# The residual x of a GRU kernel's output stage, added on TensorE through an identity matrix instead of on GpSimd

### What does this kernel compute?

```python
# x: (8, 192, 128, 128) fp32; GRU width D = 64; y = x + conv(groupnorm32(x))
def _scan_direction(x, Wi, bi, W_ih, W_hh, b_ih, b_hh, Wo, bo, transpose, reverse):
    ...
    seq = xs.reshape(b * A, T, c) @ Wi.T + bi
    hs = _gru_scan(seq, W_ih, W_hh, b_ih, b_hh)    # r, z sigmoid; n tanh(xn + r*hn); h = (1-z)*n + z*h
    out = hs @ Wo.T + bo
...
return (right + down + left + up) / 4.0             # the four scan directions
...
x = x + _L0_conv_ref(_gn(x), ...)
```

### What was edited?

For the units of the first half, the x tile is multiplied by a 64x64 identity and accumulated into the same PSUM bank as the `Wo` product, on the two quadrants that the unit's `Wo` product leaves free. The x of units 0 and 2 is for this loaded into the other half of the partitions. ScalarE's eviction with bias goes straight into `xf`, from which it is stored; `y` and GpSimd's add are gone. Each unit now has crossed products (in the middle of the step) and straight ones (at its end). The identity is built at the start: GpSimd fills zeros and ones, and ScalarE's queue writes the zeros to DRAM, the ones on the diagonal, and loads it back twice.

```diff
@@ load_x_again
                 for unit, a, lanes, channels in OUT_PARTS:
+                    if 3 * n + unit < N_ACT and unit != 1:
+                        lanes = HIGH if lanes == LOW else LOW
                     sp.dma_start(xf[lanes, k % XFS, unit, :], x_px[2 * (g - 1) + a, channels, px])\
@@ gpsimd
+            pool.memset(ident[:], 0.0)
+            pool.memset(ones[:], 1.0).then_inc(ident_zeroed, 1)
...
-            def add_x(g, u):
...
-                pool.wait_ge(unit_biased, biased)
-                pool.wait_ge(xf_loaded[k % XFS], 96 * (k // XFS + 1))
-                to = xf[:, k % XFS, u % 3, :]
-                pool.tensor_tensor(to, to, y[:, (biased - 1) % 2, :], ALU.add).then_inc(unit_added, 1)
...
-                    if g > 0 and t in unit_at and unit_at[t] < N_ACT:
-                        add_x(g, unit_at[t])
@@ scalar
+            act.wait_ge(ident_zeroed, 1)
+            act.dma_start(ident_dram, ident[LOW, :]).then_inc(ident_written, 16)
+            act.wait_ge(ident_written, 16)
+            diagonal = ident_dram.rearrange("a b -> (a b)")[0:D * D:D + 1].rearrange("(a o) -> a o", o=1)
+            act.dma_start(diagonal, ones[LOW, :], allow_slow_non_contiguous=True).then_inc(ident_written, 16)
+            act.wait_ge(ident_written, 32)
+            for lanes in (LOW, HIGH):
+                act.dma_start(ident[lanes, :], ident_dram).then_inc(ident_loaded, 16)
@@ add_bias
                 act.wait_ge(unit_ready, UNITS * (g - 1) + u + 1)
-                if k >= 2:
-                    act.wait_ge(unit_added, k - 1)
                 bias = bo_high if u % 3 == 2 else bo_low
-                act.activation(y[:, k % 2, :], unit_ps[:, :], ACT.Identity, bias=bias[:, 0:1])\
-                   .then_inc(unit_biased, 1)
+                act.activation(xf[:, k % XFS, u % 3, :], unit_ps[:, :], ACT.Identity, bias=bias[:, 0:1])\
+                   .then_inc(unit_added, 1)
@@ tensor
-                    pe.wait_ge(unit_biased, units_by_act(g, u))
+                    pe.wait_ge(unit_added, units_by_act(g, u))
...
+            def crossed_half(g, u, side):
                 if side == 0:
                     unit_begins(g, u)
                 if u % 3 == 1:
+                    px = sums(g, u, side)
+                    pe.matmul(natural(unit_ps[HIGH], side), wo_a[LOW, HIGH], px[LOW], start=side == 0,
+                              stop=u >= N_ACT, skip_group_check=True)
+                    last = pe.matmul(natural(unit_ps[LOW], side), wo_b[HIGH, LOW], px[HIGH], start=side == 0,
+                                     stop=u >= N_ACT, skip_group_check=True)
+                else:
+                    px = unit_x(g, u, side)
+                    pe.matmul(natural(unit_ps[HIGH], side), ident[LOW, :], px[LOW], start=side == 0, stop=False,
                               skip_group_check=True)
+                    last = pe.matmul(natural(unit_ps[LOW], side), ident[HIGH, :], px[HIGH], start=side == 0,
+                                     stop=False, skip_group_check=True)
+                if side == 1:
+                    last.then_inc(unit_ready if u >= N_ACT else unit_begun, 1)
+
+            def straight_half(g, u, side):
+                first = u >= N_ACT
+                if side == 0:
+                    if first:
+                        unit_begins(g, u)
+                    else:
+                        pe.wait_ge(unit_begun, units_by_act(g, u) + 1)
+                if u % 3 == 1:
+                    px = unit_x(g, u, side)
+                    weights = (ident, ident)
+                    columns_of = (slice(0, D), slice(0, D))
                 else:
+                    px = sums(g, u, side)
+                    weights = (wo_a, wo_b) if u % 3 == 0 else (wo_c, wo_c)
+                    columns_of = (LOW, HIGH)
...
+            def unit_x(g, u, side):
+                k = TILES * (g - 1) + u // 3
+                pe.wait_ge(xf_loaded[k % XFS], 96 * (k // XFS + 1))
+                return natural(xf[:, k % XFS, u % 3, :], side)
@@ scan
-                    crossed = u is not None and u % 3 == 1
-                    straight = u is not None and u % 3 != 1
+                    crossed = u is not None and (u < N_ACT or u % 3 == 1)
+                    straight = u is not None and (u < N_ACT or u % 3 != 1)
```

More of the change, by code:

```diff
@@ L61, in gru_scan_2d_kernel @@
     seq_next = nc.dram_tensor("seq_next", [P, NB, HH, BW], fp32).ap()
+    ident_dram = nc.dram_tensor("ident_dram", [D, D], fp32).ap()
     hsum_last = [nc.dram_tensor(f"hsum_last{i}", [P, NB, HH, BW], fp32).ap() for i in range(2)]
@@ L132, in gru_scan_2d_kernel @@
         work = sb("work", [P, WSLOTS * XW])
-        y = sb("y", [P, 2, TILE])
+        ident = sb("ident", [P, D])
+        ones = sb("ones", [P, 1])
         bn = sb("bn", [P, 2, NSTAT * 6])
@@ L210, in gru_scan_2d_kernel @@
         unit_ready = sem("unit_ready")
-        unit_biased = sem("unit_biased")
+        unit_begun = sem("unit_begun")
+        ident_zeroed = sem("ident_zeroed")
+        ident_written = sem("ident_written")
+        ident_loaded = sem("ident_loaded")
         unit_added = sem("unit_added")
@@ L472, in add_h @@
                 pool.tensor_tensor(px, px, as_pair(h[:, c, t % 2, :], c), ALU.add).then_inc(h_added[c], 1)
-            def add_x(g, u):
-                k = TILES * (g - 1) + u // 3
-                biased = units_by_act(g, u) + 1
-                pool.wait_ge(unit_biased, biased)
-                pool.wait_ge(xf_loaded[k % XFS], 96 * (k // XFS + 1))
-                to = xf[:, k % XFS, u % 3, :]
-                pool.tensor_tensor(to, to, y[:, (biased - 1) % 2, :], ALU.add).then_inc(unit_added, 1)
             for g in range(PAIRS):
@@ L558, in add_bias @@
             def add_bias(g, u):
-                k = units_by_act(g, u)
+                k = TILES * (g - 1) + u // 3
                 act.wait_ge(unit_ready, UNITS * (g - 1) + u + 1)
-                if k >= 2:
-                    act.wait_ge(unit_added, k - 1)
                 bias = bo_high if u % 3 == 2 else bo_low
-                act.activation(y[:, k % 2, :], unit_ps[:, :], ACT.Identity, bias=bias[:, 0:1])\
-                   .then_inc(unit_biased, 1)
+                act.activation(xf[:, k % XFS, u % 3, :], unit_ps[:, :], ACT.Identity, bias=bias[:, 0:1])\
+                   .then_inc(unit_added, 1)
             def gate_r(g, t, c):
@@ L694, in sums @@
                 return columns(hs[:, k % 2, :, rows_among_eight(finish_tile_of[u // 3]), :], side)
-            def unit_half(g, u, side):
+            def crossed_half(g, u, side):
                 if side == 0:
                     unit_begins(g, u)
-                px = sums(g, u, side)
                 if u % 3 == 1:
-                    pe.matmul(natural(unit_ps[HIGH], side), wo_a[LOW, HIGH], px[LOW], start=side == 0, stop=True,
-                              skip_group_check=True)
-                    last = pe.matmul(natural(unit_ps[LOW], side), wo_b[HIGH, LOW], px[HIGH], start=side == 0,
-                                     stop=True, skip_group_check=True)
-                else:
[L709 to L713, removed]
+                    px = sums(g, u, side)
[6 more added lines that the diff above has]
+                    pe.matmul(natural(unit_ps[HIGH], side), ident[LOW, :], px[LOW], start=side == 0, stop=False,
+                              skip_group_check=True)
+                    last = pe.matmul(natural(unit_ps[LOW], side), ident[HIGH, :], px[HIGH], start=side == 0,
+                                     stop=False, skip_group_check=True)
+                if side == 1:
+                    last.then_inc(unit_ready if u >= N_ACT else unit_begun, 1)
@@ new lines, in straight_half @@
+            def straight_half(g, u, side):
[9 more added lines that the diff above has]
+                    columns_of = (slice(0, D), slice(0, D))
+                else:
+                    px = sums(g, u, side)
+                    weights = (wo_a, wo_b) if u % 3 == 0 else (wo_c, wo_c)
+                    columns_of = (LOW, HIGH)
+                pe.matmul(natural(unit_ps[LOW], side), weights[0][LOW, columns_of[0]], px[LOW],
+                          start=first and side == 0, stop=True, skip_group_check=True)
+                last = pe.matmul(natural(unit_ps[HIGH], side), weights[1][HIGH, columns_of[1]], px[HIGH],
+                                 start=first and side == 0, stop=True, skip_group_check=True)
@@ L759, in scan @@
                     pe.wait_ge(seq_written, TILES)
+                    pe.wait_ge(ident_loaded, 32)
                 else:
@@ L781, in scan @@
                     if crossed:
-                        unit_half(g, u, 0)
+                        crossed_half(g, u, 0)
                     h_n(g, t, 1)
@@ L786, in scan @@
                     if crossed:
-                        unit_half(g, u, 1)
+                        crossed_half(g, u, 1)
                     if t + 1 < T:
@@ L793, in scan @@
                     if straight:
```

(4 more changed lines are left out.)

### Where does the old version spend its time?

The page is one execution under the profiler, slowest core; times in us unless marked ns, Lnnn a source line. Parts: engine busy times, 40 slices in busy tenths (PEclk is TensorE's granted clock), DMA queues, the critical chain, the costliest instruction groups (busy, mean ns, idle before and its releaser), DMA issues.

```text
span 2622.9 us, 77416 instructions
## 1 busy us (share of the span) xinstructions
PE 2248.0 (86%) x29248; PEld 1384.9 (53%) x29248; DVE 2063.9 (79%) x4910; ACT 1601.1 (61%) x3374; POOL 1718.6 (66%) x2268
## 2 busy tenths in 40 slices
PE   0679999899978888999978888899978888999976
PEld 0345555555545555555545555555545555555564
DVE  7229999777769999787869999888867777889854
ACT  0236666666657777666657777666657777666600
POOL 2016666667768888566658888666668999666600
PEclk9999999999989999999989999999999999999999
DMA  9983333246757775689976776589974543345299
GB/s 359 272 202 98 92 98 86 78 139 205 250 179 220 209 209 160 171 246 273 314 249 175 212 216 187 137 245 288 295 257 104 135 124 99 102 121 128 60 378 390
DMA packets 331027, 509.04 MB, mean 194 GB/s; under 512 B 36384, under 2 KB 145312, under 8 KB 329888
## 3 DMA queue, kind: packets, MB, share of 16 engines
q1 hardware_dynamic: 313248, 478.28, 62.6%
q10 hardware_dynamic: 17408, 25.80, 2.6%
HBM read 352.95 MB, written 150.99 MB: 192 GB/s over the span
## 4 chain that ended last, share of the span: by engine, by line
PE 28%; POOL 26%; DVE 14%; issue 12%; ACT 11%; DMA 4%; SPq 4%; POOLq 0%; DVEq 0%
PE bank L740 15%; POOL hsum L472 9%; POOL v L464 9%; POOL work L481 8%; PE bank L720 5%; DVE r L859 5%; ACT bank L578 4%; PE bank L677 4%; DMA work<-x 4%; ACT z L574 3%; SPq L320 3%; ACT r L570 3%; DVE bank L864 3%; DVE h L873 3%; DVE r L854 2%
## 5 line engine op out<-in xcount | busy, mean ns | idle before, releaser
L740 PE MATMUL bank<-h,wh 64*64 64x256 f32 x6144 | 1512.2, 385 | 163.2 <-DVE h L873 162.6
L720 PE MATMUL bank<-seq,wx 64*64 64x256 f32 x6144 | 1556.5, 386 | 65.4 <-DMA seq<-seq_next 22.1
L722 PE MATMUL bank<-seq,wx 64*64 64x256 f32 x6144 | 1557.4, 386 | 0.0
L741 PE MATMUL bank<-h,wh 64*64 64x256 f32 x6144 | 1520.7, 387 | 0.0
L464 POOL TENSOR_TENSOR v<-z,h 128x256 f32<-128x256 f32 x1024 | 739.9, 729 | 611.7 <-ACT z L574 609.3
L740 PEld LDWEIGHTS bank<-h,wh 64*64 64x64 f32 x6144 | 732.5, 133 | 575.0 <-PE bank L722 339.5
L720 PEld LDWEIGHTS bank<-seq,wx 64*64 64x64 f32 x6144 | 740.9, 133 | 381.8 <-DVE r L859 226.3
L472 POOL TENSOR_TENSOR hsum<-hsum,h 128x256 f32<-128x256 f32 x1024 | 750.7, 733 | 129.7 <-DVE h L873 109.4
L854 DVE SCALAR_TENSOR_TENSOR r<-bank,bhh,r 128x256 f32<-128x256 f32 x1024 | 490.7, 479 | 332.3 <-ACT r L570 279.5
L722 PEld LDWEIGHTS bank<-seq,wx 64*64 64x64 f32 x6144 | 740.1, 133 | 20.6
L741 PEld LDWEIGHTS bank<-h,wh 64*64 64x64 f32 x6144 | 733.8, 133 | 0.0
(11 more groups left out here) (88 smaller groups left out, 2092.4 us busy)
## 6 DMA issues: line engine op xcount, KB each, us to landing
work<-x SPq DMA_DIRECT2D x832, 128.0 KB, 3.8
work<-x SPq DMA_DIRECT2D x192, 384.0 KB, 4.1
out<-work SPq DMA_DIRECT2D x576, 128.0 KB, 2.4
work<-x SPq DMA_DIRECT2D x128, 512.0 KB, 5.3
work<-x SPq DMA_DIRECT2D x32, 768.0 KB, 6.6
seq_next<-work SPq DMA_DIRECT2D x48, 512.0 KB, 5.8
work<-hsum_last SPq DMA_DIRECT2D x48, 512.0 KB, 5.7
seq<-x SPq DMA_DIRECT2D x32, 512.0 KB, 14.3
```

The lines of the kernel that those rows point to most:

```text
L720: pe.matmul(as_pair(ps[LOW, :], c), wx[HIGH, gate, :], px[HIGH], start=start, stop=False, skip_group_check=True)
L722: return pe.matmul(as_pair(ps[HIGH, :], c), wx[LOW, gate, :], px[LOW], start=start, stop=False, skip_group_check=True)
L740: pe.matmul(ps[LOW, 0:N2], wh[LOW, gate, :], state[LOW], start=start, stop=True, skip_group_check=True)
L741: return pe.matmul(ps[HIGH, 0:N2], wh[HIGH, gate, :], state[HIGH], start=start, stop=True, skip_group_check=True)
```

### How long did it take before?

| | before |
|---|---|
| median of 3 runs | 2627.94 us (2626.08 to 2627.95) |
| profiled execution, its own time | 2624.73 us |
| span of the profile | 2622.9 us |
| PE / DVE / ACT / POOL busy | 86% / 79% / 61% / 66% |
| POOL z*h (L464), 1024 times | 729 ns each |
| POOL state sum (L472), 1024 times | 733 ns each |
| POOL x add (L481), 162 times | 1275 ns each |
| DVE statistics (L846), 384 times | 552 ns each |
| DVE bias and x, second half (L883), 126 times | 744 ns each |
| mean granted TensorE clock | 0.989 |

### Faster or slower?

Change in run time: -1.5%.

The kernel takes 2586.16 us (2581.66 to 2588.5, four runs) where it took 2627.01 us (2624.89 to 2627.95, four runs): 40.8 us less, a ratio of 0.9847 with a 95% interval of 0.9834 to 0.9861. The forecast was 2595 us. Nineteen more runs of the kernel before, taken beside the experiments, had a median of 2624.45 us (2618.08 to 2633.2); the experiments' ratios to before are taken against these.

What follows compares the result with a forecast made beforehand. The prediction took GpSimd, with the x add in its queue, to set the step in the first 64 steps of pairs 1 to 3. Gains of 14, 14 and 5 us: 2627.9 - 33 = 2595 us, range 2582 to 2614.

Steps and rivals of the forecast that it cites:

- a round over GpSimd, with the add in it, set the step: First 64 steps of pairs 1 to 3: GpSimd's operations fill 85% of the chain; 4.46 us a step in pair 1.
- the forecast of what comes next: Next limit without the 1.27 us add: 4.19 us a step with statistics but no units, 4.11 us with neither.
- the 11% of "issue": Chain of waits, first 64 steps of pairs 1 to 3: 11% of issue between GpSimd's multiplies, state sums and x add.
- the added products use idle quadrants: TensorE: four half-array products more per unit, on quadrants the state products leave idle; little put down for them.
- the allowance of 0.03 to 0.06 us a step: Estimated loss for TensorE's added products and ScalarE's 0.67 us eviction, which ends just before the next sigmoid.
- 14, 14 and 5: Forecast gains in us: pairs 1 and 2 from 4.46 to about 4.23 us a step, pair 3 from 4.24 to 4.16.
- The case in which both limits are reached in full: Pairs 1 to 3 gain 16 + 16 + 8 = 40 us, giving 2588 us.
- The feared loss: Crossed products wait mid-queue on TensorE; 0.4 us a step over 162 units gives about 2660 us; slower 0.04.

### Why was the prediction right, and where its sum was short?

The main cause of the 40.8 us: GpSimd's x add, 1.27 us long, sat in its queue ahead of the next step's z*h multiplies and made the round over GpSimd 4.5 us long in the steps with a unit of pairs 1 and 2, where the other engines need 4.20. With the add gone the steps fell to 4.20 us, and in pair 3 from 4.24 to 4.12 us on average. A scratch add of the same size in the same place, with no wait and no reader, brought the time back to 2627.9 us; one of half the width (0.73 us) left it at 2585.1 us.

- That a round over GpSimd, with the add in it, set the step in the first halves of pairs 1 to 3 was right, and so was the forecast of what comes next. The forecast took the 11% of "issue" in the chain of waits as time between GpSimd's operations; it is mostly a wait of GpSimd for VectorE, 0.46 us a step, as shown below. Pair 0, which has statistics but no units, showed 4.19 us a step, and pairs 1 and 2 came to 252.1 / 60 = 4.20 and 253.1 / 60 = 4.22. Steps with neither took 4.11 us, and pair 3 came to 247.0 / 60 = 4.12.
- That the added products use idle quadrants was right. Without them the kernel took 2586.4 us, and the stretch from the first to the last of pair 1's 54 evictions was 252.0 us long against 252.1.
- The step that failed is the allowance of 0.03 to 0.06 us a step for the products and for an eviction that ends just before the next sigmoid. Over the 4.19 and 4.11 us it measured 0.01 us in pairs 1 and 3, and 0.03 us in pair 2, where 1.1 of the 253.1 us come from one step in which TensorE was held up. The timeline of ScalarE in pair 3 of the kernel after shows why, a step without a unit and then one with:

```profile
2154.31 0.48 ACT L585 ACTIVATE bank<-r,bih 128x256 f32<-128x256 f32 x1 [0.27 <-DVE r L896]
2155.43 0.48 ACT L577 ACTIVATE r<-bank,brz 128x256 f32<-128x256 f32 x1 [0.65 <-PE bank L777]
...
2158.42 0.48 ACT L585 ACTIVATE bank<-r,bih 128x256 f32<-128x256 f32 x1 [0.17 <-DVE r L896]
2158.84 0.67 ACT L572 ACTIVATE work<-bank,bo_high 128x512 f32<-128x512 f32 x1
2159.55 0.48 ACT L577 ACTIVATE r<-bank,brz 128x256 f32<-128x256 f32 x1
```

From the start of the tanh (L585) to the start of the next sigmoid (L577) it is 1.12 us without the eviction and 1.13 us with it: the 0.67 us go into an idle gap of 0.65 us. So pairs 1, 2 and 3 gave 15.1, 14.1 and 7.4 us instead of 14, 14 and 5: 36.6 us and not 33. The case in which both limits are reached in full, put at a gain of 40 us and at 2588 us, is nearer to what came.
- The other 4 us of the medians are not tied to any part of the change. With the identity set-up alone the kernel before took 1.0004 times its time (0.9993 to 1.0016). Scatter can hold them: the interval of the ratio, times 2627 us, spans a gain of 36.5 to 43.6 us, single runs of the kernel after differ by 7 us, and against the median of 2624.45 us of 19 more runs of the kernel before, the gain is 38.3 us.
- The feared loss, TensorE held in the middle of its queue in every unit's step by the wait for x or for the previous eviction, did not occur: in pair 1 the same stretch took 252.1 us with the products and 252.0 us without them.

Why the round is longer than GpSimd's work: two multiplies, two sums and the add are 2 x 0.73 + 2 x 0.73 + 1.27 = 4.2 us. One step of pair 1 of the kernel before, first on GpSimd and then on VectorE, shows the rest:

```profile
893.16 1.28 POOL L481 TENSOR_TENSOR work<-work,y 128x512 f32<-128x512 f32 x1
894.39 1.43 POOL L464 TENSOR_TENSOR v<-z,h 128x256 f32<-128x256 f32 x2
...
896.98 0.72 POOL L472 TENSOR_TENSOR hsum<-hsum,h 128x256 f32<-128x256 f32 x1 [0.46 <-DVE h L873]
897.66 1.28 POOL L481 TENSOR_TENSOR work<-work,y 128x512 f32<-128x512 f32 x1
```
```profile
895.23 0.42 DVE L873 TENSOR_TENSOR h<-v,bank 128x256 f32<-128x256 f32 x1 [0.22 <-issue]
895.56 0.55 DVE L846 BATCH_NORM_STATS2 bn<-work 128x6 f32<-128x384 f32 x1
896.03 0.41 DVE L864 SCALAR_TENSOR_TENSOR bank<-z,bank 128x256 f32<-128x256 f32 x1
896.48 0.42 DVE L873 TENSOR_TENSOR h<-v,bank 128x256 f32<-128x256 f32 x1
```

The add delays the first multiply (894.39). When that ends, near 895.12, VectorE forms the first chain's state (895.23). Behind it in VectorE's queue, without a gap, stand a piece of the statistics, the second chain's last gate operation and its state (896.48). GpSimd's second sum waits for that state (896.98), and the next add stands behind the sum (897.66): 4.50 us, of which VectorE's part is 1.75 us. So the statistics on VectorE are in this round too. In pair 3, which has none, the stretch was 254.4 us long with the add in place, 12.8 us shorter than in pair 1; its steps were close to GpSimd's own 4.2 us, and its gain is half as large. No run took work off VectorE alone.

Which of TensorE, ScalarE and VectorE holds the step at 4.20 us now was not tried. The chain passes through all three.

### What carries over to other kernels?

Where several engines close a loop each step, follow the chain of waits through the stage, and the round behind it, before the busy shares: moving one operation off an engine busy 88% made the stage 15.1 us shorter, while two others were busier. The Trainium skill (Perfetto Trace Analysis, Identifying the Most-Contended Engine) takes the engine with the highest occupancy as the one to optimize first, with TensorE judged by other measures; by it that would have been VectorE at 93% in pair 1 and GpSimd at 92% in pair 3. In pair 3 the trace agrees. In pair 1 the gain was had on GpSimd, but VectorE's work is in the same round, and what taking some of it away would have won was not tried. The gain from moving work off such a round is not the work's length but the distance to the next limit: in pair 1, 1.27 us were moved per unit and 0.28 us won (15.1 us over 54 units), and 0.73 us of such work per unit could have stayed for nothing. A stage of the same kernel that lacks the moved work shows that next limit before anything is built.

### What did the runs show of the hardware?

Products of 64x64 on the two quadrants that the products beside them leave free ran beside these at no cost in time. TensorE's timeline of the kernel after, in a step of pair 1, has the state products (L776, L777) and the identity products (L716, L718) start within 0.07 us of each other:

```profile
899.11 0.38 PE L776 MATMUL bank<-h,wh 64*64 64x256 f32 x1
899.15 0.38 PE L777 MATMUL bank<-h,wh 64*64 64x256 f32 x1
899.18 0.40 PE L716 MATMUL bank<-work,ident 64*64 64x256 f32 x1
899.18 0.43 PE L718 MATMUL bank<-work,ident 64*64 64x256 f32 x1
899.33 0.38 PE L776 MATMUL bank<-h,wh 64*64 64x256 f32 x1
```

In the three rounds behind it (from 899.33, 899.54 and 899.76 us) the four start within 0.12 us. A round of these four products started every 0.21 to 0.22 us; in the kernel without identity products, rounds of two state products alone started at 900.62, 900.84, 901.05 and 901.27 us, at the same distance. In pair 1, 425 records of identity products added 3.3 us of busy time, and the stretch took 252.1 us with them and 252.0 us without. The Trainium skill (TensorEngine Tiling, Tiling Modes, Key Properties) says that different tiles of the array can load weights and multiply in parallel; by that, the trace agrees.

GpSimd's add of 128x256 fp32 took 0.73 us and that of 128x512 1.27 us, so that half the width saved only 43% of its time.
